# A language-model tower on one core: full-height last products, one normalisation less, an order per engine, and no loop

## The chip, the cores and the metric

The kernel runs on 1 core of one Trainium2 chip. The metric is the device time of one execution in microseconds (us). Three runs of the kernel before took 4579.38 to 4582.93 us, median 4581.19 us.

## What is computed

128 sequences of 128 tokens pass through a small tower of width 192. A sequence is independent of the others.

```
h  = W.T[ids], rows with id 0 set to zero                      # [128, 128, 192]
h  = h + attention0(layernorm(h))                              # 12 heads of 16
x1 = layernorm(h)                                              # kept: h = h + ffn(x1)
x  = x1 + attention1(layernorm(x1) * g1 + b1)
x  = x + gelu(x @ mlp_w1 + mlp_b1) @ mlp_w2 + mlp_b2           # 192 -> 768 -> 192
xm = layernorm(x) * g2 + b2
top 2 of 4 gates: comb = softmax of the two largest of xm @ gate_w.T + gate_b
x  = x + sum_e comb[e] * (gelu(xm @ exp_w1[e] + exp_b1[e]) @ exp_w2[e] + exp_b2[e])
h  = h + x
```

So the second attention normalises twice in a row: x1 = layernorm(h), and then layernorm(x1). With m and v the mean and the variance of h, x1 = (h - m) / sqrt(v + eps), whose mean is 0 and whose variance is v / (v + eps).

## The kernel before

**Tiles and loops.** A group is T = 4 sequences, 512 tokens; there are 32 groups. Tensors with tokens on the partitions are [128, 4, 192]; for matmuls they are transposed to columns of features, in two pieces: the first 128 features and the last 64 (the tail). Each engine runs a list of attention steps `ATT` (53, for the two attention layers L = 0 and 1) and a list of feed-forward steps `FFN` (64, for the blocks b = 0, the plain MLP, and b = 1 to 4, the experts). `drive` (L367) runs attention of group 0 alone; then `both(g, g-1)` interleaves the attention of group g with the feed-forward of group g-1; then the feed-forward of group 31 runs alone. `both(1, 0)` is written out, and groups 2 to 31 are a hardware loop, `with eng.Fori(2, groups) as g` (L382), whose waits compare semaphores with values computed in registers. The order of the two lists against each other is the string `ORDER` (L75), the same for all engines: a letter A takes the next attention step, an F the next feed-forward step. Each engine walks the same merged list and does its own part of each step, in order.

**Products with split operands.** Each f32 operand of a projection is split into a high and a low part of type float32r: `xa[0]`, `xa[1]` (attention) or `fa[0]`, `fa[1]` (feed-forward) hold the high and low parts of the first 128 features, and `xa[2]`, `xa[3]` (`fa[2]`, `fa[3]`) those of the tail, which stands twice, on partitions 0 to 63 and 64 to 127. ScalarE writes the high parts (`high`, L541; L514, L516), VectorE the low ones (`low`, L748; L686, L689). The weights have `hi`, `lo` and `tail`, whose two halves of 64 partitions are the high and the low part of the tail weights. A column block of 128 outputs in the step `up` (30 in each group) or `qk` (3 in each layer) is four products over all 128 rows (L871 hi by x[0], L872 lo by x[0], L875 hi by x[1], L879 tail by x[2]) and one over 64 rows, `low_tail` (L889):

```
def low_tail(dst, w, c, x, start, stop):
    half = slice(EB * (c % 2), EB * (c % 2) + EB)
    return pe.matmul(dst, w.tail[half, c * P:(c + 1) * P], x[3][half, :], start=start, stop=stop)
```

An even block c uses rows 0 to 63, an odd one rows 64 to 127, and the two are issued together: the even step of `up` issues its own `low_tail` last, and behind it the `low_tail` that begins the odd block, in the other PSUM buffer. For that the odd blocks of `tail` have their halves exchanged when the weights are split. The steps `v`, `out` and `gate` (`tokens_first`, L891) use five products over 128 rows.

**Steps.** In the names below a step of the attention stands in brackets with its layer and index, [turn10] being `("turn", 1, 0)`, and a feed-forward step without, up34 being `("up", 3, 4)`. `turn`, `back` and `hand` transpose 4 + 4 tiles on TensorE (L911 heads, L917 tails) and split them. `peak` computes scores, of which VectorE takes the maximum of each row (L711, tile `top`), `prob` the scores transposed, of which ScalarE takes the exponential (L532); there is one PSUM tile `att` for them, so the scores of the next sequence wait for the reader of the last. `ctx` transposes the unnormalised context, `raw` (L725). `down` multiplies the hidden tile with the second weights into the one PSUM tile `db` (L1067), which VectorE adds up (L769, L776). `gate` is 20 matmuls with 4 columns each.

**Around the second normalisation.** [stats10] takes mean and variance of r1 = h on VectorE (L636, L642), and GpSimd the power -1/2 of the variance plus eps (L426, L431, helper `rstd`). [renorm10] writes x1 to r0 (L649) and takes its statistics again, GpSimd its power again, and [norm10] normalises r0 to nx (L649), which [turn10] transposes. GpSimd adds the output bias to r0 in the step [v10] (L457), and the bias of the experts in sum00 to sum03 (L481, L487, L489), of which only the steps `total` (L494) make use.

**End of a group.** The last step of the attention is [hand10]: it transposes r0 for the feed-forward, whose first step, up00, is the next that TensorE does, one turn of the loop later.

## Time and profile before

| | |
|---|---|
| median of 3 runs | 4581.19 us |
| the profiled execution | 4581.38 us |
| its span, first to last instruction | 4579.6 us |
| TensorE matmuls busy | 4315.4 us, 94% |
| VectorE busy | 2122.3 us, 46% |
| ScalarE busy | 1991.9 us, 43% |
| GpSimd busy | 967.4 us, 21% |
| mean granted clock of TensorE | 0.973 of full speed |
| the chain that ended last | TensorE 80%, VectorE 8%, issue 8%, ScalarE 2%, GpSimd 1% |

Times in the profile are in us from the first instruction of the span, unless marked ns. PE is TensorE's matmul, PEld its weight load (it overlaps PE), DVE VectorE, ACT ScalarE, POOL GpSimd. L12 is line 12 of the kernel. Matmuls are pipelined and their ends are modelled, so the distance between the starts of two matmuls tells more than the length of one; a matmul of two f32 operands shows as two rows. Rows of equal instructions are merged, with their number as x12. A row of busy time by stretch gives from:to, its length, then busy time and (number) of PE, PEld, DVE, ACT and POOL, the granted clock as a share of full speed, the DMA share and GB/s. A turn is one call of `both`; turn g is that of attention group g. In brackets stands how long the engine was idle before the row, and for whom; "issue" is idle time in which it waited for nothing that the profile shows.

### The profile page before, as it was taken

To read this page: it belongs to the slowest core of one execution; us is meant where nothing else is said; L and a number is where in the kernel's file an instruction comes from. 1 tells how busy PE (TensorE), PEld (TensorE's weight loads), DVE (VectorE), ACT (ScalarE), POOL (GpSimd) and SP (SyncE) were. 2 spreads that over 40 slices of the span, in tenths; PEclk is the share of its full clock that TensorE was granted. 3 is DMA by queue.
4 is the path that set the end of the run, shared out by engine and by line. 5 is a ranking of instruction groups with operands and counts; after the bars stand their busy time and mean duration, and the time that the engine had idled before them with its cause. 6 is when DMAs were issued, how large, how long until landed. Compare 5 with 4: busy or idle time off the path is not lost.

```text
span 4579.6 us, 98679 instructions
## 1 busy us (share of the span) xinstructions
PE 4315.4 (94%) x38260; PEld 3475.1 (76%) x38260; DVE 2122.3 (46%) x5107; ACT 1991.9 (43%) x2522; POOL 967.4 (21%) x887
## 2 busy tenths in 40 slices
PE   5799999999999999999999999999999999999998
PEld 4687777777777777777777777777777777777777
DVE  4444444444444444544444444444444445444441
ACT  1344444444444444444444444444444444444442
POOL 1211222211222121222121222112221212221211
PEclk9799999999999999999999999999999999999999
DMA  3000000000000000000000000000000000000000
GB/s 86 5 8 7 3 8 8 8 8 4 5 8 8 8 8 2 7 8 8 8 8 1 8 8 8 8 5 5 8 8 8 8 2 7 8 8 8 8 1 8
DMA packets 40357, 40.90 MB, mean 9 GB/s; under 512 B 12064, under 2 KB 36512, under 8 KB 39968
## 3 DMA queue, kind: packets, MB, share of 16 engines
q1 hardware_dynamic: 33824, 22.03, 1.7%
q0 software_dynamic: 6144, 12.59, 1.0%
q8 instruction: 377, 6.18, 0.6%
q14 instruction: 12, 0.10, 0.0%
HBM read 22.02 MB, written 12.58 MB: 8 GB/s over the span
## 4 chain that ended last, share of the span: by engine, by line
PE 80%; DVE 8%; issue 8%; ACT 2%; POOL 1%; SPq 0%; DMA 0%; DVEq 0%; ACTq 0%; POOLq 0%
PE db L1067 26%; PE u L871 6%; PE att L989 5%; PE u L875 5%; PE u L872 5%; PE u L879 5%; PE att L964 4%; PE ob L1001 4%; PE u L889 4%; DVE top L711 3%; PE ob L1007 2%; PE ob L975 2%; PE att L911 2%; PE att L917 1%; ACT prob L532 1%
## 5 line engine op out<-in xcount | busy, mean ns | idle before, releaser
L1067 PE MATMUL db<-w,hid 128*128 128x192 f32 x7680 | 1387.8, 331 | 36.7 <-DVE xf L769 29.5
L1067 PEld LDWEIGHTS db<-w,hid 128*128 128x128 f32 x7680 | 1239.5, 190 | 119.7 <-DVE xf L769 48.7
L557 ACT ACTIVATE hid<-u,b 128x512 f32<-128x512 f32 x960 | 660.5, 688 | 1413.4 <-PE u L889 775.8
L711 DVE TENSOR_REDUCE top<-att 128x12 f32<-128x1536 f32 x256 | 450.0, 1758 | 231.9 <-PE att L964 231.9
L776 DVE SCALAR_TENSOR_TENSOR xf<-db,comb,xf 128x192 f32<-128x192 f32 x512 | 213.9, 418 | 706.1 <-PE db L1067 701.7
L871 PE MATMUL u<-fa,w_hi 128*128 128x512 f32 x960 | 478.5, 498 | 63.7 <-issue 63.0
L532 ACT ACTIVATE prob<-att 128x1536 f32<-128x1536 f32 x256 | 371.9, 1453 | 246.8 <-PE att L989 245.7
L494 POOL TENSOR_TENSOR xf<-xf,eb 128x192 f32<-128x192 f32 x128 | 75.6, 591 | 1636.5 <-DVE xf L776 1636.5
L875 PE MATMUL u<-fa,w_hi 128*128 128x512 f32 x960 | 397.9, 415 | 0.1
L879 PE MATMUL u<-fa,w_tail 128*128 128x512 f32 x960 | 396.9, 413 | 0.0
L872 PE MATMUL u<-fa,w_lo 128*128 128x512 f32 x960 | 396.6, 413 | 0.0
L871 PEld LDWEIGHTS u<-fa,w_hi 128*128 128x128 f32 x960 | 188.9, 197 | 159.5 <-issue 136.6
L725 DVE COPY raw<-ob 128x384 f32<-128x384 f32 x256 | 142.8, 558 | 334.8 <-PE ob L1001 334.8
L964 PEld LDWEIGHTS att<-k,q 32*128 32x128 f32 x6144 | 203.4, 193 | 120.1 <-DVE top L711 64.7
L964 PE MATMUL att<-k,q 32*128 32x128 f32 x6144 | 253.0, 295 | 40.9 <-DVE top L711 24.6
L989 PE MATMUL att<-q,k 32*128 32x128 f32 x6144 | 246.8, 290 | 26.5 <-ACT prob L532 26.5
L989 PEld LDWEIGHTS att<-q,k 32*128 32x128 f32 x6144 | 197.5, 188 | 80.6 <-ACT prob L532 41.7
L889 PE MATMUL u<-fa,w_tail 64*128 64x512 f32 x960 | 249.2, 514 | 1.7 <-ACT hid L557 1.7
L889 PEld LDWEIGHTS u<-fa,w_tail 64*128 64x128 f32 x960 | 94.1, 190 | 187.4 <-issue 180.8
L875 PEld LDWEIGHTS u<-fa,w_hi 128*128 128x128 f32 x960 | 191.4, 199 | 47.5 <-DVE fa L757 1.3
L879 PEld LDWEIGHTS u<-fa,w_tail 128*128 128x128 f32 x960 | 191.6, 200 | 46.5
L426 POOL TENSOR_SCALAR a_ve<-a_mv 128x4 f32<-128x4 f32 x96 | 21.9, 228 | 964.0 <-DVE a_mv L642 964.0
(186 smaller groups left out, 6814.2 us busy)
## 6 DMA issues: line engine op xcount, KB each, us to landing
out<-xf SPq DMA_DIRECT2D x128, 96.0 KB, 1.6
w<-in_exp_w SPq DMA_DIRECT2D x4, 576.0 KB, 10.0
emb<-in_table,idx POOLq DMA_INDIRECT x128, 2.7
hid<-in_exp_w SPq DMA_DIRECT2D x4, 384.0 KB, 4.4
hid<-in_exp_w SPq DMA_DIRECT2D x8, 192.0 KB, 4.6
w<-in_mlp_w SPq DMA_DIRECT2D x1, 576.0 KB, 8.1
idx<-in_ids SPq DMA_DIRECT2D x32, 2.0 KB, 1.6
hid<-in_qk_w SPq DMA_DIRECT2D x2, 192.0 KB, 5.2
```

The source lines that it names most:

```text
L532: act.activation(prob[:, i % 2, :, :], A[:, :, 0:CW], ACT.Exp, scale=SCALE).then_inc(exp_done, 1)
L557: act.activation(hid[:, b % 2, i, :], U[u % 2][:, :], ACT.Gelu, bias=b1[:, b, i:i + 1]).then_inc(gelu_done, 1)
L711: dve.tensor_reduce(top[:, i % 2, :, :].rearrange("p c (j r) -> p j c r", j=J)[:, :, :, D], A[:, :, 0:CW].rearrange("p j (c n) -> p j c n" ...
L776: dve.scalar_tensor_tensor(out=xf[:, i, :], in0=DB[:, 0:E], scalar=comb[:, i, b - 1:b], in1=xf[:, i, :], op0=ALU.mult, op1=ALU.add).then_i ...
L871: pe.matmul(dst, w.hi[:, cols], x[0][:, :], start=start, stop=False)
L872: pe.matmul(dst, w.lo[:, cols], x[0][:, :], start=False, stop=False)
L875: return pe.matmul(dst, w.hi[:, cols], x[1][:, :], start=False, stop=False)
L879: return pe.matmul(dst, w.tail[:, c * P:(c + 1) * P], x[2][:, :], start=False, stop=stop)
L889: return pe.matmul(dst, w.tail[half, c * P:(c + 1) * P], x[3][half, :], start=start, stop=stop)
L964: mm = pe.matmul(A[:, j, c * P:(c + 1) * P], q[rows, c, tok], k[rows, c, tok], start=True, stop=True)
L989: mm = pe.matmul(A[:, j, c * P:(c + 1) * P], k[rows, c, tok], q[rows, c, tok], start=True, stop=True)
L1067: mm = pe.matmul(dst, hid[:, b % 2, m, tok], w2[b][:, m, :], start=(m == 0), stop=(m == MH - 1))
```

## The change

Four things change together.

1. `weights_first` takes the place of `head_products`, `high_tail`, `four_products` and `low_tail`: each block of `up` and `qk` is five products over 128 rows, the last one `tail` by x[3] at full height (it adds the product of the two low parts of the tail, which the kernel before left out). The halves of odd tail blocks are no longer exchanged. An `up` step waits for the gelu that frees its own buffer, at its start, and no longer for that of the next.
2. [renorm10] goes. [stats10] makes two powers on GpSimd, of v + eps and of v (1 + eps) + eps², whose product with (h - m) is the twice-normalised value; [norm10] normalises r1 directly, and x1 is written by the new step [keep10], which VectorE does behind [turn10].
3. Each engine has an order of its own, `PE_ORDER`, `ACT_ORDER`, `DVE_ORDER` and `POOL_ORDER`.
4. The loop over groups is a Python loop: all 31 turns are written out, and all waits are against constants.

TensorE's order of steps, where it differs, before and after:

```
before: [v00] [v01] turn00 [peak00] up10 gate00 up11 up12 [peak01] up13 [peak02] up14 [peak03] up15 up20
after:  [v00] turn00 [v01] up10 gate00 up11 [peak00] up12 up13 [peak01] up14 [peak02] up15 up20 [peak03]
before: [peak04] [prob00] down10 [prob01] up21 [ctx00] [prob02] down11 [ctx01] [prob03] up22 [ctx02] down12
after:  down10 [peak04] [prob00] up21 down11 [prob01] up22 [ctx00] [prob02] down12 [ctx01] [prob03] up23 [ctx02]
before: [prob04] up23 [ctx03] down13 [back00] up24 up25 [out00] [out01] up30 down20 up31 down21 up32 down22 [turn10]
after:  down13 [prob04] up24 [ctx03] up25 [back00] up30 [out00] [out01] down20 up31 down21 [turn10]
before: up33 [qk10] [qk11] [qk12] [v10] [v11] down23 [peak10] up34 up35 [peak11] up40 [peak12] down30 [peak13]
after:  up32 [qk10] [qk11] [qk12] down22 [v10] [v11] up33 [peak10] down23 [peak11] up34 up35 up40 [peak12] down30 [peak13]
before: up41 down31 [peak14] [prob10] up42 down32 up43 [prob11] down33 [ctx10] [prob12] [ctx11] [prob13] up44
after:  up41 down31 [peak14] [prob10] up42 down32 [prob11] up43 [ctx10] [prob12] down33 [ctx11] [prob13] up44
```

On VectorE norm00 and turn00 come before the shuffles of [qk00] and [qk01], and [keep10] and down21 behind [turn10]. On ScalarE turn00 comes before [qk02], and [prob02] and [prob11] before up21 and up42. On GpSimd [stats10] comes before sum01, sum02 and sum03, and [v00] before stats00.

```diff
@@ -37,7 +37,7 @@
     steps = []
     for L in range(2):
         steps += [("gather", L, 0)] if L == 0 else []
-        steps += [("stats", L, 0)] + ([("renorm", L, 0)] if L else []) + [("norm", L, 0), ("turn", L, 0)]
+        steps += [("stats", L, 0), ("norm", L, 0), ("turn", L, 0)] + ([("keep", L, 0)] if L else [])
         steps += [("qk", L, i) for i in range(3)] + [("v", L, i) for i in range(2)]
         steps += [("peak", L, t) for t in range(T + 1)]
         for t in range(T + 1):
@@ -63,16 +63,11 @@
 FFN = ffn_steps()
 
 
-def merged_order():
-
-    order = ORDER
-    n_a, n_f = order.count("A"), order.count("F")
-    order += "A" * (len(ATT) - n_a) + "F" * (len(FFN) - n_f)
-    assert order.count("A") == len(ATT) and order.count("F") == len(FFN)
-    return order
-
-
-ORDER = "AFFFFFAFFFAFAFFAFAAAAFAFFFFFAFFAFAFFAAFAFFAAFAAFFAFAFFAFFAFFAAFAFFAFAFFAFAAAAAFAFFAFAFAFFAAFFFAFAAAAFAFAFAFFAFAFAFAFF"
+PE_ORDER = "FAFFFFFFAFAFAFAFAAAFFAFFFFAFFFAFAFFAFFAAFFAFFAAFAFAFAFFAFAFAFAAFFAFAAAFAAAFAAFAFAFFFAFAFFAAFFAFAAFAAFAFAFAFAFFFAAFFFA"
+ACT_ORDER = "FAFAFFFFFFFFAFAFAAFAFFAAFFFAFAFAFFFFAAAAFAAFFAFFFAFFAAFAFFAFFFAAAAAFAAFAAFAFAFFFFFAAAFAFAFAAAFFAFAAFAAAFFAAFFAFAFFFFF"
+DVE_ORDER = "FAFFFAFFFFAFAFFFAFAAFFAAFFAFAFAAAFFFFFAAAFFFAFAFFFFAAFFAAFAFFAAAFAAAFFAAFAAAFFAFAAFFFFAFFAAFAAFAFAFAFFAAFAFFAFAFAFAFF"
+POOL_ORDER = "AFFFFFAAAAFFFAFAAAFAFFFAAAFAFFAAFAFAAFAFAAFAFAFFAFAAFFAFAFAFAFFAFFFFFAFFAFAFFAAFFFFAAAAAFAFFFAAFFFFFAAFFAAAFAFFAFAFFF"
+assert all(o.count("A") == len(ATT) and o.count("F") == len(FFN) for o in (PE_ORDER, ACT_ORDER, DVE_ORDER, POOL_ORDER))
...
@@ -364,9 +359,8 @@
 
             return sum(32 if pieces[j][0] == "tail" else 16 for j in range(i % STAGES, i + 1, STAGES))
 
-        def drive(eng, attention, feed_forward):
-
-            order = merged_order()
+        def drive(eng, attention, feed_forward, order):
+
             for step in ATT:
                 attention(0, *step)
 
@@ -378,8 +372,7 @@
                     else:
                         feed_forward(g_ffn, *next(f))
 
-            both(1, 0)
-            with eng.Fori(2, groups) as g:
+            for g in range(1, groups):
                 both(g, g - 1)
             for step in FFN:
                 feed_forward(groups - 1, *step)
...
@@ -441,15 +434,29 @@
 ...
                  elif step == "stats":
+                    pool.wait_ge(stats_ready, count(stats_ready, g, L + 1))
                     if L == 0:
-                        rstd(g, stats_ready, a_mv, a_ve, ve_ready, a_rs, rstd_ready, 1, nx_ready, 0)
+                        if any_yet(x1_ready, g, 0):
+                            pool.wait_ge(x1_ready, count(x1_ready, g, 0))
+                        apart(pool, g)
+                        pool.tensor_scalar(a_ve[:, 0, :], a_mv[:, :, 1], EPS, None, ALU.add).then_inc(ve_ready, 1)
+                        pool.wait_ge(ve_ready, count(ve_ready, g, 1))
+                        pool.tensor_tensor(out=a_rs[:, 0, :], in0=a_ve[:, 0, :], in1=mhalf[:, 0, :],
+                                           op=ALU.pow).then_inc(rstd_ready, 1)
                     else:
-                        rstd(g, stats_ready, a_mv, a_ve, ve_ready, a_rs, rstd_ready, 2, nx_ready, 1)
-                elif step == "renorm":
-                    rstd(g, stats_ready, a_mv, a_ve, ve_ready, a_rs, rstd_ready, 3, x1_ready, 1)
+                        pool.wait_ge(nx_ready, count(nx_ready, g, 1))
+                        apart(pool, g)
+                        pool.tensor_scalar(a_ve[:, 0, :], a_mv[:, :, 1], EPS, None, ALU.add)
+                        pool.tensor_scalar(a_ve[:, 1, :], a_mv[:, :, 1], 1.0 + EPS, EPS * EPS, ALU.mult,
+                                           ALU.add).then_inc(ve_ready, 1)
+                        pool.wait_ge(ve_ready, count(ve_ready, g, 2))
+                        pool.tensor_tensor(out=a_rs[:, :, :], in0=a_ve[:, :, :], in1=mhalf[:, :, :],
+                                           op=ALU.pow).then_inc(rstd_ready, 1)
                 elif step == "v" and i == 0:
-                    pool.wait_ge(nx_ready, count(nx_ready, g, L + 1))
-                    if L == 0:
+                    if L == 1:
+                        pool.wait_ge(x1_ready, count(x1_ready, g, 1))
+                    else:
+                        pool.wait_ge(nx_ready, count(nx_ready, g, 1))
                         if any_yet(handoff, g, 0):
                             pool.wait_ge(handoff, count(handoff, g, 0))
                         if any_yet(f_tr, g, -2):
...
@@ -668,14 +667,12 @@
                 elif step == "stats":
                     dve.wait_ge(res_done, count(res_done, g, 2))
                     statistics(g, r1, a_bn, bn_ready, a_mv, stats_ready, 2)
-                elif step == "renorm":
-                    normalise(g, r0, r1, a_mv, a_rs, rstd_ready, 2, x1_ready)
-                    dve.wait_ge(x1_ready, count(x1_ready, g, 1))
-                    statistics(g, r0, a_bn, bn_ready, a_mv, stats_ready, 3)
+                elif step == "keep":
+                    normalise(g, r0, r1, a_mv, a_rs[:, 0, :], rstd_ready, 2, x1_ready)
                 elif step == "norm":
                     if any_yet(att_tr, g, 4 * L):
                         dve.wait_ge(att_tr, count(att_tr, g, 4 * L))
-                    normalise(g, nx, r0 if L else emb, a_mv, a_rs, rstd_ready, 1 if L == 0 else 3, nx_ready)
+                    normalise(g, nx, r1 if L else emb, a_mv, a_rs[:, L, :], rstd_ready, L + 1, nx_ready)
                 elif step == "turn" or step == "back":
                     n = 2 * (2 * L + (0 if step == "turn" else 1))
                     dve.wait_ge(att_hi, count(att_hi, g, n + 1))
...
@@ -863,30 +860,22 @@
                 mm.then_inc(folded, 1)
             pe.wait_ge(ready, 1)
 
-            def head_products(dst, w, c, x, start, hi=None, lo=None):
+            def weights_first(dst, w, c, x, parts=None):
 
                 cols = slice(c * P, (c + 1) * P)
-                if hi is not None:
-                    pe.wait_ge(*hi)
-                pe.matmul(dst, w.hi[:, cols], x[0][:, :], start=start, stop=False)
+                if parts:
+                    pe.wait_ge(*parts[0])
+                pe.matmul(dst, w.hi[:, cols], x[0][:, :], start=True, stop=False)
                 pe.matmul(dst, w.lo[:, cols], x[0][:, :], start=False, stop=False)
-                if lo is not None:
-                    pe.wait_ge(*lo)
-                return pe.matmul(dst, w.hi[:, cols], x[1][:, :], start=False, stop=False)
-
-            def high_tail(dst, w, c, x, stop):
-
-                return pe.matmul(dst, w.tail[:, c * P:(c + 1) * P], x[2][:, :], start=False, stop=stop)
-
-            def four_products(dst, w, c, x, start, stop):
-
-                head_products(dst, w, c, x, start)
-                return high_tail(dst, w, c, x, stop)
-
-            def low_tail(dst, w, c, x, start, stop):
-
-                half = slice(EB * (c % 2), EB * (c % 2) + EB)
-                return pe.matmul(dst, w.tail[half, c * P:(c + 1) * P], x[3][half, :], start=start, stop=stop)
+                if parts:
+                    pe.wait_ge(*parts[1])
+                pe.matmul(dst, w.hi[:, cols], x[1][:, :], start=False, stop=False)
+                if parts:
+                    pe.wait_ge(*parts[2])
+                pe.matmul(dst, w.tail[:, cols], x[2][:, :], start=False, stop=False)
+                if parts:
+                    pe.wait_ge(*parts[3])
+                return pe.matmul(dst, w.tail[:, cols], x[3][:, :], start=False, stop=True)
 
             def tokens_first(dst, x, t, w, c0, m, parts=None):
 
@@ -932,19 +921,10 @@
                         if any_yet(res_done, g, 2 * L):
                             pe.wait_ge(res_done, count(res_done, g, 2 * L))
                     dst = A[:, (2, 3, 0)[i], :]
-                    if i == 0:
-                        head_products(dst, wqk[L], 0, xa, True, hi=(att_hi, count(att_hi, g, 4 * L + 1)),
-                                      lo=(att_lo, count(att_lo, g, 4 * L + 1)))
-                        pe.wait_ge(att_hi, count(att_hi, g, 4 * L + 2))
-                        high_tail(dst, wqk[L], 0, xa, False)
-                        pe.wait_ge(att_lo, count(att_lo, g, 4 * L + 2))
-                        low_tail(dst, wqk[L], 0, xa, False, True).then_inc(qk_done, 1)
-                        low_tail(A[:, 3, :], wqk[L], 1, xa, True, False)
-                    elif i == 1:
-                        four_products(dst, wqk[L], 1, xa, False, True).then_inc(qk_done, 1)
-                    else:
-                        four_products(dst, wqk[L], 2, xa, True, False)
-                        low_tail(dst, wqk[L], 2, xa, False, True).then_inc(qk_done, 1)
+                    n = 4 * L
+                    parts = ((att_hi, count(att_hi, g, n + 1)), (att_lo, count(att_lo, g, n + 1)),
+                             (att_hi, count(att_hi, g, n + 2)), (att_lo, count(att_lo, g, n + 2)))
+                    weights_first(dst, wqk[L], i, xa, parts if i == 0 else None).then_inc(qk_done, 1)
                 elif step == "v":
                     if i == 1:
                         pe.wait_ge(kback_out, count(kback_out, g, C * L + 1))
@@ -1028,25 +1008,14 @@
             def feed_forward(g, step, b, i):
                 if step == "up":
                     u = MH * b + i
-                    if i % 2 == 0:
-                        if any_yet(gelu_done, g, u - 1):
-                            pe.wait_ge(gelu_done, count(gelu_done, g, u - 1))
-                        n = {0: 0, MH: 2}.get(u)
-                        if n is not None:
-                            head_products(U[0][:, :], w1[b], i, fa, True, hi=(f_hi, count(f_hi, g, n + 1)),
-                                          lo=(f_lo, count(f_lo, g, n + 1)))
-                            pe.wait_ge(f_hi, count(f_hi, g, n + 2))
-                            high_tail(U[0][:, :], w1[b], i, fa, False)
-                            pe.wait_ge(f_lo, count(f_lo, g, n + 2))
-                        else:
-                            four_products(U[0][:, :], w1[b], i, fa, True, False)
-                        if any_yet(gelu_done, g, u):
-                            pe.wait_ge(gelu_done, count(gelu_done, g, u))
-                        apart(pe, g)
-                        low_tail(U[0][:, :], w1[b], i, fa, False, True).then_inc(up_done, 1)
-                        low_tail(U[1][:, :], w1[b], i + 1, fa, True, False)
-                    else:
-                        four_products(U[1][:, :], w1[b], i, fa, False, True).then_inc(up_done, 1)
+                    if any_yet(gelu_done, g, u - 1):
+                        pe.wait_ge(gelu_done, count(gelu_done, g, u - 1))
+                    n = {0: 0, MH: 2}.get(u)
+                    parts = None
+                    if n is not None:
+                        parts = ((f_hi, count(f_hi, g, n + 1)), (f_lo, count(f_lo, g, n + 1)),
+                                 (f_hi, count(f_hi, g, n + 2)), (f_lo, count(f_lo, g, n + 2)))
+                    weights_first(U[u % 2][:, :], w1[b], i, fa, parts).then_inc(up_done, 1)
                 elif step == "gate":
                     pe.wait_ge(dn_out, count(dn_out, g, T))
                     for t in range(T):
```

## Rows read from the trace of the kernel before

**Rows 1.** The page: busy time of the engines, and the queue that brings instructions.
```profile
PE 4315.4 (94%) x38260; PEld 3475.1 (76%) x38260; DVE 2122.3 (46%) x5107; ACT 1991.9 (43%) x2522; POOL 967.4 (21%) x887
...
q8 instruction: 377, 6.18, 0.6%
```

**Rows 2.** Busy time by stretch: from [hand10] of turn 1 to that of turn 31.
```profile
315.72:4480.03 4164.31, 3994.96 (x35762) 3216.69 (x35760) 1956.11 (x4710) 1874.07 (x2370) 901.83 (x810) 0.98 0.03 7
```

**Rows 3.** Waits of TensorE in that stretch (us, times, longest us).
```profile
PE u L871 <- issue: 63.0, 29, 2.5
PE att L989 <- ACT prob L532: 23.4, 30, 0.8
PE ob L1007 <- DVE raw L725: 20.4, 30, 0.7
PE att L964 <- DVE top L711: 15.7, 30, 0.5
PE att L964 <- DVE val L701: 8.8, 30, 0.3
```

**Rows 4.** Timeline of TensorE, turn 1: [turn10], [hand10], and up00 of turn 2.
```profile
261.53 0.60 PE L911 MATMUL att<-ident,nx 128*128 128x128 f32 x4
...
315.72 0.60 PE L911 MATMUL att<-ident,r 128*128 128x128 f32 x4
...
317.01 0.50 PE L871 MATMUL u<-fa,w_hi 128*128 128x512 f32 x1 [0.25 <-ACT fa L547]
...
317.74 0.50 PE L875 MATMUL u<-fa,w_hi 128*128 128x512 f32 x1
```

**Rows 5.** The same of turn 15: from [turn10] over [qk10] to the next up00.
```profile
2200.66 0.66 PE L911 MATMUL att<-ident,nx 128*128 128x128 f32 x4
...
2203.54 0.50 PE L889 MATMUL att<-xa,wqk_tail 64*128 64x512 f32 x2
2203.97 0.51 PE L871 MATMUL att<-xa,wqk_hi 128*128 128x512 f32 x1
2204.31 0.40 PE L872 MATMUL att<-xa,wqk_lo 128*128 128x512 f32 x1
...
2205.70 0.39 PE L879 MATMUL att<-xa,wqk_tail 128*128 128x512 f32 x1
2206.02 0.50 PE L889 MATMUL att<-xa,wqk_tail 64*128 64x512 f32 x1
2206.45 0.35 PE L896 MATMUL att<-wv_hi,xa 128*128 128x192 f32 x1
...
2254.92 0.60 PE L911 MATMUL att<-ident,r 128*128 128x128 f32 x4
...
2257.95 0.50 PE L871 MATMUL u<-fa,w_hi 128*128 128x512 f32 x1 [2.00 <-issue]
```

**Rows 6.** Timeline before [turn10] of turn 15: TensorE behind [out01], VectorE's normalisations.
```profile
2190.62 0.42 PE L871 MATMUL u<-fa,w_hi 128*128 128x512 f32 x1
...
2194.69 1.24 DVE L649 TENSOR_SCALAR r<-r,a_mv,a_rs 128x192 f32<-128x192 f32 x4
...
2199.35 1.25 DVE L649 TENSOR_SCALAR nx<-r,a_mv,a_rs 128x192 f32<-128x192 f32 x4 [1.33 <-POOL a_rs L431]
```

**Rows 7.** The page's costliest groups: GpSimd's addition of eps.
```profile
L426 POOL TENSOR_SCALAR a_ve<-a_mv 128x4 f32<-128x4 f32 x96 | 21.9, 228 | 964.0 <-DVE a_mv L642 964.0
```

**Rows 8.** Timeline: [turn10] of group 0, which runs alone.
```profile
129.29 1.12 PE L911 MATMUL att<-ident,nx 128*128 128x128 f32 x4 [9.34 <-DVE nx L649]
```

**Rows 9.** Timeline of turn 15: norm00 on VectorE, turn00 on TensorE.
```profile
2141.82 1.25 DVE L649 TENSOR_SCALAR n<-xf,f_mv,f_rs 128x192 f32<-128x192 f32 x4
2144.17 0.60 PE L911 MATMUL u<-ident,n 128*128 128x128 f32 x4
```

**Rows 10.** Busy time by stretch (columns as Rows 2), behind gate00 and behind up00.
```profile
2150.50:2153.90 3.40, 3.40 (x10) 2.21 (x8) 1.49 (x8) 0.69 (x1) 0.00 (x0) 0.50 0.00 0
...
2259.80:2263.20 3.40, 3.40 (x10) 2.16 (x9) 0.00 (x0) 1.27 (x2) 3.07 (x3) 0.50 0.32 87
```

More of the change, by code:

```diff
@@ L147, in tower @@
         before = sb("before", [P, NEXP, NEXP])
-        mhalf = sb("mhalf", [P, T])
+        mhalf = sb("mhalf", [P, 2, T])
         idx = sb("idx", [P, T], I32)
@@ L167, in tower @@
         a_mv = sb("a_mv", [P, T, 2])
-        a_ve = sb("a_ve", [P, T])
-        a_rs = sb("a_rs", [P, T])
+        a_ve = sb("a_ve", [P, 2, T])
+        a_rs = sb("a_rs", [P, 2, T])
         xf = sb("xf", [P, T, E])
@@ L211, in tower @@
         h0_ready = sem("h0_ready", 1)
-        bn_ready = sem("bn_ready", 3)
-        stats_ready = sem("stats_ready", 3)
-        ve_ready = sem("ve_ready", 3)
-        rstd_ready = sem("rstd_ready", 3)
+        bn_ready = sem("bn_ready", 2)
+        stats_ready = sem("stats_ready", 2)
+        ve_ready = sem("ve_ready", 2)
+        rstd_ready = sem("rstd_ready", 2)
         x1_ready = sem("x1_ready", 1)
@@ L355, in _ @@
             store(0)
-            with sp.Fori(2, groups - 1) as g:
+            for g in range(2, groups - 1):
                 load_idx(g + 1)
@@ L399, in _ @@
                 const(pool.memset(t[:, :], 0.0), False)
-            const(pool.memset(mhalf[:, :], -0.5), False)
+            const(pool.memset(mhalf[:, :, :], -0.5), False)
             const(pool.memset(ident[:, :], 0.0), False)
@@ L430, in rstd @@
                     pool.wait_ge(last_sem, count(last_sem, g, last_n))
-                pool.tensor_tensor(out=rs[:, :], in0=ve[:, :], in1=mhalf[:, :], op=ALU.pow).then_inc(rs_sem, 1)
+                pool.tensor_tensor(out=rs[:, :], in0=ve[:, :], in1=mhalf[:, 0, :], op=ALU.pow).then_inc(rs_sem, 1)
             def attention(g, step, L, i):
@@ L494, in feed_forward @@
                     pool.tensor_tensor(out=xf[:, i, :], in0=xf[:, i, :], in1=eb[:, i, :], op=ALU.add).then_inc(final, 1)
-            drive(pool, attention, feed_forward)
+            drive(pool, attention, feed_forward, POOL_ORDER)
         @block.scalar
@@ L569, in _ @@
             act.wait_ge(ready, 1)
-            drive(act, attention, feed_forward)
+            drive(act, attention, feed_forward, ACT_ORDER)
         @block.vector
@@ L603, in _ @@
                     dve.wait_ge(split_hi, i + 1)
-                    if w.cols % (2 * P):
-                        dve.tensor_tensor(out=w.tail[EB:P, :], in0=s[EB:P, 0:w.cols], in1=w.tail[EB:P, :].bitcast(F32),
-                                          op=ALU.subtract).then_inc(split_done, 1)
-                        continue
-                    raw_pairs = s[:, 0:w.cols].rearrange("p (c a n) -> p c a n", a=2, n=P)
-                    pairs = w.tail[:, :].rearrange("p (c a n) -> p c a n", a=2, n=P)
-                    dve.tensor_tensor(out=pairs[EB:P, :, 0, :], in0=raw_pairs[EB:P, :, 0, :],
-                                      in1=pairs[EB:P, :, 0, :].bitcast(F32), op=ALU.subtract)
-                    dve.tensor_tensor(out=pairs[0:EB, :, 1, :], in0=raw_pairs[0:EB, :, 1, :],
-                                      in1=pairs[0:EB, :, 1, :].bitcast(F32), op=ALU.subtract).then_inc(split_done, 1)
+                    dve.tensor_tensor(out=w.tail[EB:P, :], in0=s[EB:P, 0:w.cols], in1=w.tail[EB:P, :].bitcast(F32),
+                                      op=ALU.subtract).then_inc(split_done, 1)
             for half in range(2):
@@ L833, in gate_weights @@
                                   op=ALU.mult).then_inc(comb_ready, 1)
-            drive(dve, attention, feed_forward)
+            drive(dve, attention, feed_forward, DVE_ORDER)
         @block.tensor
@@ L1075, in feed_forward @@
                     tails_to_columns(DB, n3).then_inc(f_tr, 1)
-            drive(pe, attention, feed_forward)
+            drive(pe, attention, feed_forward, PE_ORDER)
 def kernel(**inputs):
```

2 lines of the change are left out of this document (1 added, 1 removed).

## The prediction

> **What bounds the kernel now.** I read the page's busy times first, then the stretches by turn, TensorE's waits, and last its timeline, start by start. TensorE's matmuls are busy for 94% of the span and no other engine for more than 46% [rows 1], so TensorE sets the time. From [hand10] of turn 1 to that of turn 31 pass 4164.31 us, which is 138.8 us for each of 30 turns [rows 2]. What TensorE does not wait for it must do, so the sum has four kinds of terms: products made cheaper, the turn of the loop, waits that the order makes, and stretches at the lower clock. It is made against the profiled execution (4581.38 us, its span 4579.6 us), which stands 0.19 us above the median of the runs.
>
> **The products.** A full-height product of 512 columns takes 0.232 us from start to start: from L872 at 2204.31 to L879 at 2205.70 are six of them [rows 5]. Half-height ones cost more. L879 to the single L889 takes 0.32, and that L889 to the next instruction 0.43; the pair (x2, one start) takes 0.43 as well, and the product after it 0.34 instead of 0.232 [rows 5]. So an even and an odd block next to each other spend 0.32 + 0.43 + 0.34 = 1.09 us where the change spends four distances of 0.232 = 0.93: it gains 0.16. Where something else stands between the two, the even block spends 0.32 + 0.43 and the odd one 0.23 between its last product and the next instruction, 0.98, against again 0.93: a gain of 0.05. Each turn has 15 pairs in `up`. In the new order of TensorE 5 of them stand together (the old one has 5 too): 5 x 0.16 + 10 x 0.05 = 1.3 us a turn, 41 us in 31 turns, and about 2 us in the feed-forward that runs alone. In `qk` the pair of blocks 0 and 1 gains 0.16 and the single block 2 gains 0.75 - 0.46 = 0.29, so 0.45 for each of 64 layers, 29 us. Together 72 us. Bounds: if only the distance after a pair were saved, half of that; nothing here can give more than the 1.09 and 0.75 us themselves.
>
> The Trainium skill, TensorEngine Tiling (Array Packing), When to Use Tiling, says that a contraction of at most 64 rows should be packed two to the array, for up to twice the speed. By that rule the pair would be one product's time and the change would add one for each pair. The same page's Key Properties say that a change of tiling mode drains TensorE, and the 0.43 us after a single L889 agrees with that.
>
> **The turn of the loop.** Turn 1 is written out and turn 15 is a turn of the loop. From [turn10] to [hand10] they take the same, 315.72 - 261.53 = 54.19 and 2254.92 - 2200.66 = 54.26 us [rows 4, 5]: waits against registers cost TensorE nothing, and code written out is supplied as fast. The difference is at the join. Entering turn 2, up00 starts 1.29 us behind [hand10] and its third product, which needs VectorE's low part, 2.02 us behind [rows 4]. After a turn of the loop up00 starts 3.03 us behind, with 2.00 us of idle time that nothing releases, and its third product 3.03 + 0.34 + 0.23 = 3.60 [rows 5]. The change saves 1.58 us, and 29 turns show that wait [rows 3]: 46 us. ScalarE and VectorE do not hide it, as the 2.02 us are already theirs.
>
> The Trainium skill, Runtime: NRT & Kernel Launch, Instruction fetch mechanics, says that a taken branch to code outside the fetched window forces a fetch before execution goes on, and that straight code is streamed. The trace agrees, with its 2.00 us at the join.
>
> **The second normalisation.** Before, [turn10] follows TensorE's end of [out01] by 2200.66 - 2190.62 = 10.04 us, filled with three `up` and three `down`; nx is made at 2199.35. After, nx can be made where x1 was, at 2194.69, plus one more addition of 0.23 us on GpSimd [rows 7], so it is ready at 2194.92 + 1.24 = 2196.16, 5.5 us after [out01] [rows 6]. The new order has only down20, up31 and down21 there, about 5.2 us by the same rows (3 ups and 3 downs are 10.0). That leaves a wait of 0.4 us where there was next to none: in the steady turns this edit gains nothing on TensorE, its 2.8 us of VectorE work were beside other work. [keep10] (1.24 us on VectorE, behind [turn10]) is read by [v10] on GpSimd, and that by [out10] some 45 us later: hidden. In group 0, alone, TensorE waits 9.34 us for nx [rows 8], and the shorter chain saves 2199.35 - 2194.92 = 4.4 us.
>
> **The orders.** Three waits of the steady turn lose their cause. [prob01] waits 23.4 / 30 = 0.78 us for the exponential behind one `down`; now up21 and down11 stand there. [ctx11] waits 0.68 for `raw` right behind [prob12]; now down33 is between. [peak00] waits 0.29 for `val`; now up10, gate00 and up11 come first. [peak02] waits 0.52 for the maxima behind one odd `up` of four products; up14 now has five, which leaves 0.3 [rows 3]. Gain 0.78 + 0.68 + 0.29 + 0.22 = 1.97 us. New waits: turn00 now comes one half of `v` earlier (ten products; 1.16 us, an estimate from the 2.32 us of the whole step in this turn's timeline between the last L889 and turn00) and 0.45 us by the cheaper `qk`, at 2144.17 - 1.61 = 2142.56, but n3 is not ready before 2141.82 + 1.25 = 2143.07 [rows 9]: 0.5 us. [turn10] 0.4, [out00] behind one `up` 0.1, [peak11] behind one `down` 0.1. Net 0.87 us in each of 31 turns: 27 us. GpSimd now holds sum01 to sum03 (some 10 us) behind [stats10], which costs nothing, since only the steps `total` at the end of the turn read them. I take this value with bounds of 0 and 60 us, since each queue is in order and a wait of one can be passed on to another.
>
> **The clock.** Granted is 2.4 GHz but for stretches of 3.4 us at half of it (1.2 GHz), each of which costs 1.7 us of work. One follows gate00 in nearly every turn, and one follows the wait at the join in 14 of the 30; one of each stands in [rows 10]. Before the first TensorE did 20 matmuls of 4 columns, which stay; before the second it stood idle for 2 us, which goes. So 14 x 1.7 = 24 us; bounds 0, and 80 us if all of the 2% that the mean clock lacks [rows 2] came back.
>
> **Sum.** 72 + 46 + 4 + 27 + 24 = 173 us: 4581 - 173 = 4408 us.
>
> **Rivals.** (A) The orders give nothing back and the low-clock stretches stay, since those behind gate00 already show that idle time is not needed for one: 4581 - 72 - 46 - 4 = 4459 us, up to 4500 if new waits of 1.3 us a turn come on top. For it: VectorE and ScalarE are each some 46% busy, and an order fitted to one timing can fail in another. (B) The denser stream holds the clock up behind gate00 too in half the turns, or the waits vanish altogether: 25 to 60 us less, 4350 to 4385. Against it: gate00 itself is unchanged. (C) The other side: half-height products do share the array and a full-height one cannot. Place: every pair in `up` and `qk`; price: one distance of 0.232 us added for each of 544 pairs, +126 us, while the other terms still give 101: 4581 + 126 - 101 = 4606 us. It decides from a price of 0.19 us a pair (101 / 544). For it speaks that the two L889 start together; against it the 0.43 us after one alone and after two alike [rows 5]. This is also what the packing rule of the Trainium skill would give. (D) The change doesn't do what it says: the stream of instructions, 6.18 MB in both forms [rows 1], stalls TensorE in written-out code as the branch does, once or more in a turn; then the 46 and 24 us stay: 4478 us. Turn 1 speaks against it.
>
> **How the numbers follow.** Forecast 0.57 (4385 to 4430), A 0.21, B 0.14, C 0.03, D 0.02, anything else 0.03. The range of 4350 to 4475 us takes in the forecast and most of A and B. A measurement of this kernel tells 0.2%, 9 us. Slower takes in C and part of the rest, 0.04; within 0.2% 0.02; faster 0.94.
>
> **What would show it.** In the profile after: L889's form gone and five starts 0.23 us apart; up00 1.3 us behind [hand10] in all turns; no wait at [prob01] and [ctx11], and new ones of about 0.5 us at turn00 and 0.4 at [turn10]; [turn10] of group 0 waiting about 5 us; low-clock stretches left behind gate00 alone; a turn of 133 to 134 us. I would be wrong if a turn took over 136 us, if the product behind L879 took more than 0.3 us, or if idle time for "issue" appeared within turns.

## The result

The changed kernel takes 4601.73 us (median of 6 runs, 4598.16 to 4614.03) against 4580.28 us (4574.3 to 4585.64) for the kernel before: a ratio of 1.005, 95% interval 1.0036 to 1.0064. It is 21 us slower; 173 us less were forecast. The time lies outside the range, on the other side. It lies close to the 4606 us of rival C, but by coincidence: what C needs, a full-height product that costs more than a shared half-height one, is not what the traces and runs below show. The profiled execution took 4600.52 us, its span is 4598.8 us, and the mean granted clock 0.965 (0.973 before).

### The profile after

The page, busy time by engine:

```profile
PE 4249.5 (92%) x38260; PEld 3632.9 (79%) x38260; DVE 2230.3 (48%) x4846; ACT 2055.8 (45%) x2584; POOL 952.0 (21%) x855
```

TensorE is busy for 66 us less than in [rows 1], in a span that is 19 us longer. VectorE did away with a normalisation's statistics and is busy for 108 us more. The page's costliest groups say on which line (busy us, mean ns of one | idle before it, and what ended it):

```profile
L868 PE MATMUL u<-fa,w_hi 128*128 128x512 f32 x960 | 449.8, 469 | 12.6 <-ACT fa L554 10.6
...
L900 PE MATMUL att<-ident,nx 128*128 128x128 f32 x512 | 94.7, 317 | 215.9 <-DVE nx L648 214.5
...
L648 DVE TENSOR_SCALAR nx<-r,a_mv,a_rs 128x192 f32<-128x192 f32 x128 | 210.8, 1705 | 68.1 <-POOL a_rs L453 68.1
```

The subtraction and multiplication of [norm10] takes 1705 ns for a tile of 128 x 192. VectorE's other groups of the same line and the same shape list some 375 ns. And TensorE waits 214.5 us for its result. TensorE's waits between [hand10] of turn 1 and that of turn 31, to be read against [rows 3]:

```profile
PE att L900 <- DVE nx L648: 190.2, 30, 6.4
...
PE u L868 <- ACT fa L554: 10.2, 30, 0.3
PE u L900 <- DVE n L648: 8.7, 30, 0.3
PE att L944 <- DVE top L708: 7.2, 30, 0.2
```

The waits for "issue", `prob`, `raw` and `val` of [rows 3] are gone, as the prediction has it. One wait of 6.3 us in each turn has come. The timeline of turn 15 around it:

```profile
2199.36 0.23 POOL L449 TENSOR_SCALAR a_ve<-a_mv 128x4 f32<-128x4 f32 x1 [32.30 <-DVE a_mv L641]
2199.65 0.20 POOL L450 TENSOR_SCALAR a_ve<-a_mv 128x4 f32<-128x4 f32 x1
2199.93 1.67 POOL L453 TENSOR_TENSOR a_rs<-a_ve,mhalf 128x8 f32<-128x8 f32 x1
2201.56 1.47 POOL L494 TENSOR_TENSOR n<-eb,comb 128x768 f32<-128x768 f32 x1
2203.12 1.80 POOL L496 TENSOR_TENSOR eb<-eb,n 128x768 f32<-128x768 f32 x1
2204.99 1.47 POOL L494 TENSOR_TENSOR n<-eb,comb 128x768 f32<-128x768 f32 x1
2206.55 1.80 POOL L496 TENSOR_TENSOR eb<-eb,n 128x768 f32<-128x768 f32 x1
...
2201.70 6.76 DVE L648 TENSOR_SCALAR nx<-r,a_mv,a_rs 128x192 f32<-128x192 f32 x4 [2.13 <-POOL a_rs L453]
...
2208.52 1.12 PE L900 MATMUL att<-ident,nx 128*128 128x128 f32 x4 [6.34 <-DVE nx L648]
```

[stats10] of GpSimd releases two things at once: VectorE's [norm10], and GpSimd's own sum01, sum02 and sum03, which the new order has put right behind it. The four instructions of [norm10] last as long as the first four of the sums: both begin at 2201.6 to 2201.7 and end at 2208.4 to 2208.5. That is one instruction of VectorE for each of GpSimd, 6.76 us in place of 1.24. In TensorE's order [turn10] is next, so it stands idle. Busy time of that stretch and of the one behind it (columns as Rows 2):

```profile
2196.93:2207.30 10.37, 5.25 (x31) 4.73 (x29) 7.97 (x14) 0.00 (x0) 7.56 (x7) 1.00 0.00 0
2207.30:2214.10 6.80, 5.58 (x17) 4.74 (x18) 4.03 (x8) 2.19 (x4) 5.38 (x4) 0.50 0.01 2
```

From 2207.3, 1.2 us before the wait ends, the granted clock is 1.2 GHz for 6.8 us, twice as long as in the stretches of [rows 10]; TensorE works in 5.58 us of them. A stretch of at least this length stands at [turn10] in each of the 31 turns. Behind gate00, where the low clock stood in 30 turns before the change, it stands in 5. In all, (1 - 0.965) x 4599 = 161 us of clock are lost, against (1 - 0.973) x 4580 = 124 us before.

The end of turn 15 and the start of up00:

```profile
2267.05 0.60 PE L900 MATMUL att<-ident,r 128*128 128x128 f32 x4
...
2268.42 0.47 PE L868 MATMUL u<-fa,w_hi 128*128 128x512 f32 x1 [0.34 <-ACT fa L554]
2268.73 0.40 PE L869 MATMUL u<-fa,w_lo 128*128 128x512 f32 x1
2269.06 0.51 PE L872 MATMUL u<-fa,w_hi 128*128 128x512 f32 x1
```

up00 follows [hand10] by 1.37 us, and its third product by 2.01 us, where the prediction had 1.29 and 2.02. The half-height form is gone from `up` and `qk`. A turn takes 139.4 us ([turn10] starts at 260.05 in turn 1 and at 4440.65 in turn 31), more than the 136 us that the prediction named as a sign that it is wrong.

### The profile page after: what moved, and what is told of

Read it like the earlier page. It is cut to its first block, busy times and chain, and to the rows that moved or that the text cites. A ratio compares the mean times of both kernels' runs of the same rounds, so it can differ in the third digit from the quotient of the medians.

```text
span 4598.8 us, 90861 instructions
## 1 busy us (share of the span) xinstructions
PE 4249.5 (92%) x38260; PEld 3632.9 (79%) x38260; DVE 2230.3 (48%) x4846; ACT 2055.8 (45%) x2584; POOL 952.0 (21%) x855
## 3 DMA queue, kind: packets, MB, share of 16 engines
q8 instruction: 303, 4.96, 0.5%
## 4 chain that ended last, share of the span: by engine, by line
PE 80%; DVE 10%; issue 5%; POOL 4%; ACT 1%; SPq 0%; DMA 0%; DVEq 0%; POOLq 0%; ACTq 0%
PE db L1036 23%; PE u L868 6%; PE att L944 5%; PE att L969 5%; PE u L872 5%; DVE nx L648 5%; PE u L878 5%; PE u L869 5%; PE u L875 5%; PE ob L981 4%; PE ob L955 2%; PE att L900 2%; PE ob L987 2%; DVE top L708 2%; PE att L906 1%
## 5 line engine op out<-in xcount | busy, mean ns | idle before, releaser
L564 ACT ACTIVATE hid<-u,b 128x512 f32<-128x512 f32 x960 | 648.6, 688 | 866.5 <-PE u L878 864.2
L868 PE MATMUL u<-fa,w_hi 128*128 128x512 f32 x960 | 449.8, 469 | 12.6 <-ACT fa L554 10.6
L872 PE MATMUL u<-fa,w_hi 128*128 128x512 f32 x960 | 390.1, 406 | 0.0
L878 PE MATMUL u<-fa,w_tail 128*128 128x512 f32 x960 | 387.9, 404 | 0.0
L869 PE MATMUL u<-fa,w_lo 128*128 128x512 f32 x960 | 387.1, 403 | 0.0
L875 PE MATMUL u<-fa,w_tail 128*128 128x512 f32 x960 | 385.3, 401 | 0.0
L546 ACT ACTIVATE nx<-nx 128x256 f32<-128x256 f32 x128 | 53.4, 417 | 660.4 <-DVE nx L648 591.2
L900 PE MATMUL att<-ident,nx 128*128 128x128 f32 x512 | 94.7, 317 | 215.9 <-DVE nx L648 214.5
L900 PEld LDWEIGHTS att<-ident,nx 128*128 128x128 f32 x512 | 71.5, 161 | 231.0 <-DVE nx L648 211.8
L868 PEld LDWEIGHTS u<-fa,w_hi 128*128 128x128 f32 x960 | 186.4, 194 | 75.8 <-issue 47.9
L648 DVE TENSOR_SCALAR nx<-r,a_mv,a_rs 128x192 f32<-128x192 f32 x128 | 210.8, 1705 | 68.1 <-POOL a_rs L453 68.1
```

Of the source, the lines that this page charges most:

```text
L564: act.activation(hid[:, b % 2, i, :], U[u % 2][:, :], ACT.Gelu, bias=b1[:, b, i:i + 1]).then_inc(gelu_done, 1)
L648: ins = dve.tensor_scalar(dst[:, t, 0:E], src[:, t, 0:E], mv[:, t, 0:1], rs[:, t:t + 1], ALU.subtract, ALU.mult)
L868: pe.matmul(dst, w.hi[:, cols], x[0][:, :], start=True, stop=False)
L869: pe.matmul(dst, w.lo[:, cols], x[0][:, :], start=False, stop=False)
L872: pe.matmul(dst, w.hi[:, cols], x[1][:, :], start=False, stop=False)
L875: pe.matmul(dst, w.tail[:, cols], x[2][:, :], start=False, stop=False)
```

## The experiments

"Before" is the time of the kernel before on the same chip, in us; the last column is the mean granted clock of the profiled execution.

| run | what it is | us | before | ratio, 95% interval | clock |
|---|---|---|---|---|---|
| the change | | 4601.73 | 4580.28 | 1.005 (1.0036 to 1.0064) | 0.965 |
| e1_sums_first | the change, GpSimd's sums before [stats10] | 4390.73 | 4584.78 | 0.9574 (0.9558 to 0.959) | 0.979 |
| e2_other_form | the change, [norm10] in another form | 4622.26 | 4584.78 | 1.0084 (1.0068 to 1.0101) | 0.960 |
| e3_loop_only | before, written-out turns | 4457.27 | 4584.78 | 0.9715 (0.9698 to 0.9732) | 0.983 |
| e4_full_height_only | before, full-height products | 4503.9 | 4584.78 | 0.9823 (0.9799 to 0.9847) | 0.977 |
| e5_loop_and_products | before, e3 and e4 together | 4413.94 | 4586.29 | 0.9626 (0.961 to 0.9642) | 0.978 |
| e6_one_order | the change, one order for all engines | 4401.92 | 4586.29 | 0.9602 (0.9586 to 0.9618) | 0.979 |
| e7_fewer_tables | e1, 2 table loads less a turn | 4382.99 | 4586.29 | 0.9558 (0.9542 to 0.9574) | 0.981 |
| e8_split_power | e1, [norm10]'s power first | 4341.65 | 4586.29 | 0.947 (0.9454 to 0.9486) | 0.985 |
| e9_best | e8 and e7 together | 4332.1 | 4586.45 | 0.9453 (0.9437 to 0.9469) | 0.987 |
| e10_split_late_sums | e8, the sums late again | 4519.08 | 4586.45 | 0.9861 (0.9845 to 0.9878) | 0.966 |

### e1_sums_first: is it the place of the sums?

GpSimd's merged list, with only the steps in which GpSimd has work, before and after the edit (only `POOL_ORDER` differs):

```diff
-[gather00] up00 [stats00] [v00] stats00 norm00 sum00 [stats10] sum01 sum02 sum03 [v10] total00 ...
+[gather00] up00 [stats00] [v00] stats00 norm00 sum00 sum01 sum02 sum03 [stats10] [v10] total00 ...
```

> The changed kernel with one thing moved: GpSimd does sum01, sum02 and sum03 before [stats10], as in the kernel before, and not behind it. Theory (port): in the changed kernel the four subtractions and multiplications of [norm10] take 6.76 us in place of 1.24 because GpSimd's sums run at the same time, TensorE waits 6.5 us a turn at [turn10], and the low clock that follows costs 2 to 3 us more. Then this kernel's [norm10] takes 1.25 us, the wait falls to some 0.4 us, a turn takes 131 to 134 us, and the time is 4360 to 4430 us. Rival (order): VectorE's slow [norm10] comes from its operands r1 and the interleaved powers in a_rs; then it stays at 6.8 us and the time at 4600 us.

It took 4390.73 us: 211 us less than the change, and 194 us less than before, with 132.6 us a turn. The timeline at [norm10] and [turn10], the same turn:

```profile
2108.91 0.23 POOL L449 TENSOR_SCALAR a_ve<-a_mv 128x4 f32<-128x4 f32 x1 [21.87 <-DVE a_mv L641]
...
2109.48 1.67 POOL L453 TENSOR_TENSOR a_rs<-a_ve,mhalf 128x8 f32<-128x8 f32 x1
...
2111.25 1.25 DVE L648 TENSOR_SCALAR nx<-r,a_mv,a_rs 128x192 f32<-128x192 f32 x4 [2.13 <-POOL a_rs L453]
...
2112.56 0.66 PE L900 MATMUL att<-ident,nx 128*128 128x128 f32 x4 [0.84 <-DVE nx L648]
```

[norm10] is back at 1.25 us from the same operands, and the wait at 0.84 us. The operands are out, and the place of the sums is the cause. Of the 211 us, the wait is (190.2 - 25.0) / 30 = 5.5 us a turn, 171 us in 31 turns (25.0 us is what this kernel's waits list for the same row), and the clock 161 - (1 - 0.979) x 4391 = 69 us. The two add up to 240 us, as they overlap by some 30: the low clock begins while TensorE still waits (in turn 15 by 1.2 us), and costs nothing there. In the turns of e1 the low clock is left behind gate00 alone, in 25 of them, as the prediction had it.

### e2_other_form: which instruction is held up?

```diff
-    ins = dve.tensor_scalar(dst[:, t, 0:E], src[:, t, 0:E], mv[:, t, 0:1], rs[:, t:t + 1], ALU.subtract, ALU.mult)
+    ins = dve.scalar_tensor_tensor(out=dst[:, t, 0:E], in0=src[:, t, 0:E], scalar=mv[:, t, 0:1],
+                                   in1=rs[:, t:t + 1].to_broadcast([P, E]), op0=ALU.subtract, op1=ALU.mult)
```

> The changed kernel with GpSimd's order left as it is; only [norm10] uses another form of VectorE instruction, scalar_tensor_tensor with the power broadcast as second tensor, in place of tensor_scalar. Theory (port), its narrow form: only VectorE's tensor_scalar between two SBUF tiles is held up by GpSimd; the other form takes 4 x 0.35 = 1.4 us beside the sums and the time falls to 4370 to 4450 us. Its wide form: any VectorE instruction with two SBUF inputs is held up while GpSimd reads SBUF; then [norm10] stays at 5 to 7 us and the time near 4600 us. Rival (operands): no change either, but then e1_sums_first shows none as well.

It took 4622.26 us, so the wide form holds. The four instructions in group 0, which runs alone and has no sums beside it, and then in turn 15:

```profile
123.04 1.40 DVE L649 SCALAR_TENSOR_TENSOR nx<-r,a_mv,a_rs 128x192 f32<-128x192 f32 x4 [2.43 <-POOL a_rs L453]
...
2211.38 6.86 DVE L649 SCALAR_TENSOR_TENSOR nx<-r,a_mv,a_rs 128x192 f32<-128x192 f32 x4 [2.12 <-POOL a_rs L453]
```

With two inputs in SBUF this form is held up as well, 6.86 us in place of 1.40. VectorE's instructions with an input in PSUM are not. In the kernel before the same sums run from 2158 to 2170 (GpSimd first), beside VectorE's maxima and additions, which keep their lengths:

```profile
2158.24 1.48 POOL L481 TENSOR_TENSOR eb<-eb,comb 128x768 f32<-128x768 f32 x1 [11.47 <-DVE comb L831]
2159.80 1.48 POOL L487 TENSOR_TENSOR n<-eb,comb 128x768 f32<-128x768 f32 x1
...
2158.15 1.76 DVE L711 TENSOR_REDUCE top<-att 128x12 f32<-128x1536 f32 x1
2159.82 0.55 DVE L718 TENSOR_TENSOR q<-ob,q 128x384 f32<-128x384 f32 x1
2160.98 1.76 DVE L711 TENSOR_REDUCE top<-att 128x12 f32<-128x1536 f32 x1 [0.61 <-PE att L964]
```

So the sums were beside work that they did not hold up, and were moved to a place where VectorE works from SBUF to SBUF and TensorE waits for it.

The Trainium skill, SBUF — State Buffer, section "SBUF: two separate sides", says that VectorE and GpSimd share one pair of ports, that the lock on it is exclusive and is held for a whole instruction, and that VectorE wants it in its two-port modes or with two inputs in SBUF. The traces agree: tensor_scalar goes one instruction for one and takes 6.76 us, the form with two inputs 6.86 us, and a reduction from PSUM keeps its 1.76 us. That tensor_scalar works in a two-port mode here is not shown by a run.

### e10_split_late_sums: the lateness of the sums, or the meeting?

This is e8 (below) with the order of GpSimd that the change has. Between the power that [norm10] needs and the first sum now lie 1.3 us of operations on 128 x 4 elements.

> The split power with the order of GpSimd as in the changed kernel, sum01 to sum03 behind [stats10]. Between nx's power and the first sum now lie an addition and a power for [keep10], 1.3 us of small operations, as long as [norm10] (1.24 us). Theory (port, held per instruction of GpSimd): [norm10] finishes in 1.2 to 1.6 us and TensorE's wait of 6.4 us at [turn10] goes, although the sums come as late as in the changed kernel; now [keep10] (behind [turn10]) may meet the sums: up to 6.8 us, which delays down21 and the shuffles of [qk10] on VectorE. So 4345 to 4420 us. Rival (it is the lateness of the sums, or any work of GpSimd, that counts): [norm10] stays above 4 us and the time above 4500 us.

It took 4519.08 us, above the range expected, and where the rival had the time; the rival's other sign, [norm10] above 4 us, did not come. The timeline, GpSimd first:

```profile
2163.72 1.02 POOL L452 TENSOR_TENSOR a_rs<-a_ve,mhalf 128x4 f32<-128x4 f32 x1
2164.82 0.23 POOL L454 TENSOR_SCALAR a_ve<-a_mv 128x4 f32<-128x4 f32 x1
2165.14 1.04 POOL L456 TENSOR_TENSOR a_rs<-a_ve,mhalf 128x4 f32<-128x4 f32 x1
2166.14 1.48 POOL L497 TENSOR_TENSOR n<-eb,comb 128x768 f32<-128x768 f32 x1
...
2164.85 1.25 DVE L651 TENSOR_SCALAR nx<-r,a_mv,a_rs 128x192 f32<-128x192 f32 x4 [1.19 <-POOL a_rs L452]
...
2168.68 6.00 DVE L651 TENSOR_SCALAR r<-r,a_mv,a_rs 128x192 f32<-128x192 f32 x4
2174.60 0.40 DVE L776 SCALAR_TENSOR_TENSOR xf<-db,comb,xf 128x192 f32<-128x192 f32 x1
```

The sums stand as late in the order as in the change, and [norm10] takes 1.25 us (2164.85 to 2166.10), as it ends before the first of them begins (2166.14). The price has moved to [keep10], 6.00 us in place of 1.24. Behind it on VectorE stands down21, and for that TensorE's down22 waits, in this kernel the longest of TensorE's waits in total:

```profile
PE db L1039 <- DVE xf L776: 98.3, 58, 3.2
```

The meeting is what costs. My expectation of at most 4420 us left out that with a wait of 3 us the low clock comes again (mean 0.966, where e8 has 0.985).

### e3_loop_only

The two `Fori` of the kernel before become Python loops, as in the change.

> The kernel before with all 31 turns written out and nothing else changed. From my prediction: 46 us for 29 joins and up to 24 us of low clock behind them, so 4510 to 4535 us. Rival: written-out code stalls elsewhere (supply of instructions), 4560 us or more.

It took 4457.27 us: 127 us less, where 46 + 24 = 70 were forecast, and so below the range expected. TensorE's waits show no "issue" any more. The clock gives 124 - (1 - 0.983) x 4456 = 48 us instead of 24: the low stretches behind gate00 have mostly gone too (12 turns have one, 30 before), although gate00 is the same. And the wait at [prob01] has gone, which I had put down to the order. ScalarE, the exponential of [prob00], before in turn 15, then before in turn 1, which was written out already:

```profile
2163.78 0.69 ACT L557 ACTIVATE hid<-u,b 128x512 f32<-128x512 f32 x1 [0.73 <-PE u L889]
2165.18 1.28 ACT L532 ACT_TABLE_LOAD   x1 [0.71 <-PE att L989]
2166.48 1.45 ACT L532 ACTIVATE prob<-att 128x1536 f32<-128x1536 f32 x1
...
225.47 0.69 ACT L557 ACTIVATE hid<-u,b 128x512 f32<-128x512 f32 x1 [0.65 <-PE u L889]
226.18 1.28 ACT L532 ACT_TABLE_LOAD   x1
227.47 1.45 ACT L532 ACTIVATE prob<-att 128x1536 f32<-128x1536 f32 x1
```

In a turn of the loop the table load waited 0.71 us for the matmuls of [prob00]; written out it runs ahead of them, behind the gelu. That is 0.7 us of [prob01]'s 0.78: some 22 us. 46 + 48 + 22 = 116 us of the 127 are accounted for. Why the load comes late in a turn of the loop was not tried by itself; that it is the waits against registers is a guess.

### e4_full_height_only and e5_loop_and_products

e4 takes `weights_first` and its callers, and the undivided split of the tails, from the change; e5 adds e3.

> The kernel before with full-height last products (weights_first) and nothing else changed; the loop and the one order stay. From my prediction: 1.3 + 0.9 us a turn, 72 us in all, so about 4508 us, 4495 to 4540. Rival (C), half-height products share the array: 4580 + 126 = 4706 us.

> The kernel before with the written-out turns and the full-height products, but with its two normalisations and its one order. Alone the two gave 127 and 81 us. Theory (sum): they add up, 4580 - 208 = 4370 us within 15, faster than the changed kernel with the sums first (4391), so that the orders and the shorter normalisation together cost 20 us on TensorE and gave none. Rival (orders pay): the two overlap in the low clock, this takes 4400 to 4430 us, and the orders and the shorter normalisation give 10 to 40 us on top.

e4 took 4503.9 us, 81 us less, with 72 forecast; array sharing (C), by which it would have taken 126 us more, is out. The term is right in size for partly wrong reasons. The clock gave 124 - (1 - 0.977) x 4503 = 20 us of it, and new waits took some back: in e4 TensorE waits 22.4 us for `val`, 25.3 for the maxima and 10.5 for nx, in [rows 3] 8.8, 15.7 and none.

e5 took 4413.94 us, 172 us less, not 208: the rival was right, the two overlap. Its clock is 0.978, lower than that of e3 alone (0.983). So the clock's share does not add up over these edits: alone 48 and 20 us, together 124 - (1 - 0.978) x 4410 = 27.

### e6_one_order

```diff
-PE_ORDER = ..., ACT_ORDER = ..., DVE_ORDER = ..., POOL_ORDER = ...
+all four = the string ORDER of the kernel before, over the new step lists
```

> The changed kernel with one order for all engines, the string of the kernel before over the new step lists; GpSimd then has its sums before [stats10], and TensorE one up block more between [out01] and [turn10]. Everything else as changed. Theory (sum): the orders gave 27 us at most by removed waits, which come back here, and [turn10] waits less: 4385 to 4420 us. Rival (orders cost): 4365 to 4385 us.

It took 4401.92 us. From e5 to here the second normalisation from the first one's statistics gives 12 us; from here to e1 the four orders, with GpSimd's sums left early, give 11. The four executions of each kernel lie up to 9 us apart, so both are small but outside the spread. All of the change but the place of three sums is worth 194 us.

### e7_fewer_tables, e8_split_power, e9_best

ScalarE's list shows only steps in which ScalarE has work.

```diff
 # e7, ScalarE's list
-up41 [prob10] [prob11] up42 [prob12] up43 [prob13]
+up41 [prob10] [prob11] [prob12] up42 up43 [prob13]
 # e8, GpSimd in [stats10]: the addition and power for a_rs[:, 1], then those for a_rs[:, 0]
-pool.tensor_tensor(out=a_rs[:, :, :], in0=a_ve[:, :, :], in1=mhalf[:, :, :], op=ALU.pow)
+pool.tensor_tensor(out=a_rs[:, 1, :], in0=a_ve[:, 1, :], in1=mhalf[:, 1, :], op=ALU.pow)   # [norm10] waits for this
+pool.tensor_tensor(out=a_rs[:, 0, :], in0=a_ve[:, 0, :], in1=mhalf[:, 0, :], op=ALU.pow)   # [keep10] for this
```

> The changed kernel with the sums first, and on ScalarE [prob10], [prob11], [prob12] before up42 and up43, so that it goes from gelu to exponential and back 2 table loads less in each of 31 turns (62 loads, the number by which the changed kernel exceeds the one before, 376 to 314). Theory: the loads of 1.28 us lie in ScalarE's idle time, no change: 4391 us within 10. Rival (tables cost): up to 62 x 1.28 = 79 us less.

> The changed kernel with the sums first, and on GpSimd in [stats10] the addition and the power for [norm10] alone first, those for [keep10] behind. The power over 8 elements takes 1.67 us in the changed kernel, that over 4 took 1.04, and one addition of 0.23 goes too. Theory: nx is ready 0.86 us earlier, the wait of 0.83 us at [turn10] goes, 31 x 0.83 = 26 us less: 4360 to 4375 us. Rival (something else holds [turn10], such as down20 on VectorE): no change, 4391 us.

> The sums first, the split power and ScalarE's order with fewer table loads together (e1, e8 and e7). They gave 4342 (split power) and 8 us (tables, on the base of e1). Theory: 4330 to 4342 us; the 8 us came with less low clock (95.7 to 81.6 us of it), of which the split-power kernel has only 47.8 left, so less than 8 may remain.

e7, with 62 table loads less (376 to 314), gave 8 us of the 79 that they last, at the edge of what was expected: they lie in idle time for the most part. The clock, 0.979 to 0.981, gives 9 us, as much as the whole gain. e8 gave 49 us, twice the 26 of the wait. The power that [norm10] needs takes 1.02 us again and nothing stands before it but one addition; [turn10] waits no more, and the other half is clock: 92 - (1 - 0.985) x 4338 = 27 us. e9, with both, took 4332.1 us, 0.9453 of the time before: the fastest kernel of the study.

## Why the prediction was wrong

- **The step that failed** is the sentence on GpSimd in "The orders": that sum01 to sum03 behind [stats10] cost nothing, "since only the steps `total` at the end of the turn read them". It asked who reads the result. It did not ask what runs beside the instructions: they start at the same release as [norm10], on the path of TensorE, and [norm10] then takes 6.76 us in place of 1.25. Price: 211 us (e1), which turns a gain of 194 us into a loss of 21 (the two times of the kernel before differ by 4). No rival named it. Rival A allowed for new waits, but at 1.3 us a turn; this one is 6.3. The bounds of 0 and 60 us for the orders left out a cost, though the same sentence says that a wait of one queue can be passed on to another.
- **The products** were right in size, 81 us measured alone for 72 forecast, though 20 of the 81 are clock and new waits took some back; the rival of array sharing fell. One distance was left out: behind the single L889 of [qk12] the first product of [v10] takes 0.19 us (2206.45 to 2206.64 in turn 15), the next ones 0.11.
- **The join** was right (1.37 us to up00). The loop as a whole was mis-sized, 127 us for 70: 24 more of clock, and 22 of the table load at [prob01], with 11 left open. The 22 were to be read from turn 1, where [prob01] does not wait; I had compared turn 1 with turn 15 only from [turn10] to [hand10].
- **The second normalisation**: forecast 4 us and none in the steady turn, 12 us measured in one order (e6 against e5). The wait at [turn10] without the sums is 0.84 us and not 0.4, since the power over 8 elements takes 1.67 us where that over 4 took 1.04. The sum had only the extra addition. In group 0 TensorE waits 5.9 us at [turn10], where 5 were expected, so 3.4 of the 12 us are there (9.34 to 5.92); the rest was not traced.
- **The orders**: the waits for `prob`, `raw` and `val` went, [peak02] has 7.2 / 30 = 0.24 us (0.3), turn00 8.7 / 30 = 0.29 us (0.5). The net term of 27 us was 11: 24 of the 27 stood on the wait for `prob`, most of which went with the loop (23.4 us, 5.5 in e6).
- **The clock**: 24 us were forecast to come back. The changed kernel lost 37 more, with the long low stretch at [turn10] in every turn; without the wait (e1) 124 - 92 = 32 came back.
- **The stream of instructions**: rival D put it at 6.18 MB in both forms, but [rows 1] shows the kernel before alone. The page of the changed kernel has 4.96 MB on that queue and 0.84 on a second one. No idle time for "issue" came of it.
- With the sums in place the kernel takes 4391 us, and 4408 were forecast. The terms missed on both sides (the loop by +57, the products by +9, their overlap by -36, the normalisation by +8, the orders by -16) and the misses largely cancelled; that is luck and no confirmation of each.

## What to carry to other kernels

When a step is moved on VectorE or GpSimd, ask not only who waits for its result but which instruction of the other engine starts at the same release: VectorE's tensor_scalar from SBUF to SBUF, and its form with two inputs in SBUF, went one instruction for one with GpSimd's tensor_tensor. Put GpSimd's long tensor work beside VectorE's reads of PSUM, or ahead of the statistics whose result both engines wait for. And of two results that one instruction can make together, make first the one on the path: 1.02 us instead of 1.67 was worth 49 us of 4391.
